# A state-space block and a feed-forward net on one core: the first three groups' dt and dt*x are spread by TensorE products instead of DRAM round trips, with a fourth dt slot and reordered loads

**Profile.** One profiled execution on the slowest core, in us unless ns is written; L12 is line 12 of the kernel. 1 busy time (PEld: TensorE's weight loads), 2 busy tenths in 40 slices (PEclk: granted clock), 3 DMA queues, 4 the chain that ended last, 5 costly groups with the idle time before them and its releaser, 6 DMA issues.

```text
span 1135.6 us, 12707 instructions
## 1 busy us (share of the span) xinstructions
PE 998.2 (88%) x3744; PEld 427.3 (38%) x3744; DVE 999.5 (88%) x1438; ACT 894.7 (79%) x1255; POOL 859.3 (76%) x515
## 2 busy tenths in 40 slices
PE   4346699999999998998999999999999999998897
PEld 1112234343343434344343434434343433434343
DVE  1499999999999999999999999999999999999611
ACT  4386689988888887988888998888889898887331
POOL 1276786988889796877979798888979788888640
PEclk8677699999999999999999999999999999999999
DMA  4989679494959779393977949395976939395000
GB/s 114 221 232 234 133 179 212 114 242 96 244 111 231 166 170 231 80 244 84 234 160 173 227 107 245 94 250 110 219 180 164 235 94 244 81 243 124 9 10 10
DMA packets 65845, 186.01 MB, mean 164 GB/s; under 512 B 9968, under 2 KB 29424, under 8 KB 49392
## 3 DMA queue, kind: packets, MB, share of 16 engines
q1 hardware_dynamic: 65248, 184.89, 69.7%
q10 hardware_dynamic: 528, 0.32, 0.1%
HBM read 163.15 MB, written 22.02 MB: 163 GB/s over the span
## 4 chain that ended last, share of the span: by engine, by line
ACT 48%; PE 19%; DMA 17%; issue 8%; DVE 6%; SPq 1%; POOL 1%; ACTq 0%; DVEq 0%; POOLq 0%
ACT dA L422 19%; DMA dtr<-scr_dt 13%; PE G L784 5%; PE G L762 4%; ACT L491 4%; PE G L769 3%; ACT hid L491 3%; DVE hb L659 3%; DMA xdr<-scr_xd 2%; PE Y L753 2%; ACT dts L470 2%; ACT soft L470 2%; DMA xT_sb<-xT_d 2%; ACT soft L473 2%; ACT L422 2%
## 5 line engine op out<-in xcount | busy, mean ns | idle before, releaser
L357 POOL TENSOR_TENSOR pb<-hb,crep 128x1024 f32<-128x1024 f32 x256 | 603.2, 2364 | 155.4 <-DVE hb L659 147.5
L659 DVE TENSOR_TENSOR_SCAN hb<-dA,U 128x512 f32<-128x512 f32 x512 | 594.4, 1203 | 0.0
L422 ACT ACTIVATE dA<-dtr,negA 128x510 f32<-128x510 f32 x512 | 333.6, 710 | 84.9 <-DMA dtr<-scr_dt 70.5
L652 DVE TENSOR_TENSOR U<-X,xdr 128x512 f32<-128x512 f32 x512 | 326.9, 685 | 30.9 <-DMA xdr<-scr_xd 17.9
L762 PE MATMUL G<-hid,h_sb 128*128 128x512 f32 x512 | 234.5, 602 | 21.8 <-ACT g L491 21.0
L762 PE MATMUL G<-g,h_sb 128*128 128x512 f32 x512 | 234.3, 601 | 0.0
L753 PE MATMUL Y<-pb,sel_sb 128*32 128x512 f32 x1024 | 141.6, 626 | 23.6 <-POOL pb L357 23.6
L762 PEld LDWEIGHTS G<-hid,h_sb 128*128 128x128 f32 x512 | 93.5, 190 | 160.6 <-issue 124.5
L762 PEld LDWEIGHTS G<-g,h_sb 128*128 128x128 f32 x512 | 93.3, 189 | 138.3 <-issue 136.5
L399 POOL TENSOR_TENSOR hid<-hid,g 128x512 f32<-128x512 f32 x64 | 81.0, 1276 | 26.8 <-ACT g L573 26.2
L784 PE MATMUL G<-w_sb,hid 128*128 128x128 f32 x480 | 61.9, 291 | 23.6 <-ACT hid L491 23.6
(11 more groups left out here) (99 smaller groups left out, 997.8 us busy)
## 6 DMA issues: line engine op xcount, KB each, us to landing
dtr<-scr_dt SPq DMA_DIRECT2D x64, 1024.0 KB, 9.8
xdr<-scr_xd SPq DMA_DIRECT2D x64, 1024.0 KB, 12.3
brep<-scr_rows SPq DMA_DIRECT2D x32, 256.0 KB, 10.1
crep<-scr_rows SPq DMA_DIRECT2D x32, 256.0 KB, 10.5
scr_dt<-dts SPq DMA_DIRECT2D x128, 64.0 KB, 2.5
scr_xd<-xds SPq DMA_DIRECT2D x128, 64.0 KB, 3.5
xT_sb<-xT_d SPq DMA_DIRECT2D x16, 256.0 KB, 7.2
xtok_sb<-xtok_d SPq DMA_DIRECT2D x16, 256.0 KB, 10.0
```

The costliest lines, as they stand in the source:

```text
L357: nc.gpsimd.tensor_tensor(pb[:, qs:qs + 2, :], hb[:, hs:hs + 2, :], crep[:, b % 2, g:g + 1, :].to_broadcast([P, 2, TB]), ALU.mult).then_in ...
L422: nc.scalar.activation(halves(dA[:, u % DA_RING, :])[:, :, 1:SEQ], halves(dtr[:, slot, q, :])[:, :, 1:SEQ], ACT.Exp, scale=negA[:, u:u + 1 ...
L652: nc.vector.tensor_tensor(U[i][:], X[:], xdr[:, slot, q + i, :], ALU.mult).then_inc(s_u, 1)
L659: nc.vector.tensor_tensor_scan(hb[:, 2 * (v % H_PAIRS) + i, :], dA[:, u % DA_RING, :], U[i][:], 0.0, ALU.mult, ALU.add).then_inc(s_h, 1)
```

**Old kernel.**

- time, median of 3 runs: 1142.07 us (1138.49 to 1145.43)
- the profiled execution's own time, its span: 1137.36 us, 1135.6 us
- VectorE busy: 999.5 us, 88% of the span
- TensorE busy: 998.2 us, 88%
- ScalarE busy: 894.7 us, 79%
- GpSimd busy: 859.3 us, 76%
- VectorE busy in 0-30 / 30-50 / 50-70 / 70-90 us: 4.09 / 7.03 / 19.93 / 20.00 us
- VectorE busy in 217-284 / 284-352 us: 64.96 / 65.79 us
- DMA: GB/s in 0-30 / 30-50 / 50-70 / 70-90 / 90-120 us: 120 / 216 / 285 / 175 / 235
- loads `dtr`, `xdr`: issue to landing, median of 64: 9.8 us, 12.3 us

**Computes.**

```python
xz = x @ W_in.T
x_ssm, z = split(xz, 2)                       # 256 channels each
x_ssm = silu(conv1d_causal(x_ssm, conv_w, 4 taps) + conv_b)
proj = x_ssm @ W_x.T                          # B (16), C (16), one dt input
dt = softplus(proj[..., -1:] * W_dt[:, 0] + b_dt)
A = -exp(A_log)
def step(h, (dt_t, B_t, C_t, x_t)):           # over the 256 steps
    dA = exp(dt_t[..., None] * A)
    h = dA * h + (x_t * dt_t)[..., None] * B_t[:, None, :]
    y = einsum('bdn,bn->bd', h, C_t)
y = (ys + x_ssm * D) * silu(z)
x = layernorm(x + y @ W_out.T)
```

**Modification.** For groups 0 to 2 of block 0, dt and dt*x are no longer read from slots. A new constant `rep` repeats each channel over eight partitions by a product on TensorE, first of dt into one of four PSUM banks (G0, G1, G2, Y1), from which ScalarE makes dA, then of dt*x into the same bank, from which VectorE makes U with `brep` in place of X. Block 0 then loads three parities instead of four. There are four `dtr` slots instead of three; `soft` shares memory with `xds`. In each later block both dt loads of the first channel half are issued together, ahead of B, and the dt*x load comes after B. Block 1's x has its own space (`x1T`) and an early load, and block 0's z projection and block 1's first projections come later. The product with the diagonal of D remains.

```diff
-SLOTS = 3
+DT_SLOTS, XD_SLOTS = LOADS, 3
...
-        BROWS0, BDT0 = U[1][:], G2
+        BROWS0, BDT0 = U[1][:], U[0][:]
+
+        BREP = (G0, G1, G2, Y1)
...
+        def by_product(b, k):
+
+            return b == 0 and k < 3
+
+        def load_of(b, k):
 
             c, i = divmod(k, GROUPS // NC)
-            return c, i % PARITIES, i < PARITIES
+            return c, i % PARITIES, k == 3 if b == 0 and c == 0 else i < PARITIES
...
             load_xT(0)
+            sp.dma_start(rep_sb[:], rep).then_inc(s_rep, 16)
...
+            load_xT(1)
...
+            spread_B(0, 1)
             sp.wait_ge(s_dts[0], 16 * GT)
-            spread_steps(0, 0, 0, scr_dt, dtr, s_dtr)
+            spread_steps(0, 0, 1, scr_dt, dtr, s_dtr)
             sp.wait_ge(s_xds[0], 16 * GT)
-            spread_steps(0, 0, 0, scr_xd, xdr, s_xdr)
-            spread_steps(0, 0, 1, scr_dt, dtr, s_dtr)
             spread_steps(0, 0, 1, scr_xd, xdr, s_xdr)
-            spread_B(0, 1)
-            spread_C(0, (1,))
-            sp.wait_ge(s_z, 2)
-            load_xT(1)
...
@@ in run(j), the SP queue @@
                     sp.wait_ge(s_dts[0], 16 * GT * (A + 1))
                     sp.wait_ge(s_dA, TILES * j + 4 * GT)
-                    spread_steps(A, 0, 0, scr_dt, dtr, s_dtr)
-                    sp.wait_ge(s_dt, 2 * A + 2)
-                    store_steps(A, 1, scr_dt, dts, s_dts)
+                    for e in range(PARITIES):
+                        spread_steps(A, 0, e, scr_dt, dtr, s_dtr)
+                    sp.wait_ge(s_store, 16 * NT * (A + 1))
+                    spread_B(A, 0)
                     sp.wait_ge(s_xds[0], 16 * GT * (A + 1))
                     sp.wait_ge(s_u, TILES * j + 4 * GT)
                     spread_steps(A, 0, 0, scr_xd, xdr, s_xdr)
+                    spread_C(A, (0,))
+                    sp.wait_ge(s_dt, 2 * A + 2)
+                    store_steps(A, 1, scr_dt, dts, s_dts)
...
-                    sp.wait_ge(s_dA, TILES * j + 7 * GT)
-                    spread_steps(A, 0, 1, scr_dt, dtr, s_dtr)
...
@@ ScalarE, decay(b, u) @@
+                if by_product(b, k):
+                    act.wait_ge(s_rdt, u + 1)
...
-                nc.scalar.activation(halves(dA[:, u % DA_RING, :])[:, :, 1:SEQ], halves(dtr[:, slot, q, :])[:, :, 1:SEQ],
+                nc.scalar.activation(halves(dA[:, u % DA_RING, :])[:, :, 1:SEQ], halves(BREP[q] if by_product(b, k) else dtr[:, slot, q, :])[:, :, 1:SEQ],
...
@@ ScalarE, before the first block @@
-            copy_z(0, 0)
-            copy_z(0, 1)
-            fill_X(0, 0)
             act.wait_ge(s_aneg, 1)
             act.wait_ge(s_zero, 3)
-            for u in range(AHEAD):
+            for u in range(2):
+                decay(0, u)
+            fill_X(0, 0)
+            for u in range(2, AHEAD):
                 decay(0, u)
...
@@ VectorE @@
-                            nc.vector.tensor_tensor(U[i][:], X[:], xdr[:, slot, q + i, :], ALU.mult).then_inc(s_u, 1)
+                            if by_product(j, k):
+                                dve.wait_ge(s_rxd, 2 * v + i + 1)
+                                nc.vector.tensor_tensor(U[i][:], BREP[q + i], brep[:, states_of(k), :], ALU.mult).then_inc(s_u, 1)
+                            else:
+                                nc.vector.tensor_tensor(U[i][:], X[:], xdr[:, slot, q + i, :], ALU.mult).then_inc(s_u, 1)
...
-                    if v == 1 and j == 0:
+                    if v == 4 and j == 0:
                         taps(1)
...
@@ TensorE @@
+            def replicate(e, q, x, s_o):
+                rows32 = slice(q * 2 * SD, (q + 1) * 2 * SD)
+                nc.tensor.matmul(BREP[q], rep_sb[rows32, e, :], x[rows32, 0, :], start=True, stop=True,
+                                 skip_group_check=True, tile_position=(q * 2 * SD, 0)).then_inc(s_o, 1)
...
             dt_proj(0)
-            pe.wait_ge(s_pre0, 4)
-            z_proj(0, 0)
-            pe.wait_ge(s_zc, 1)
-            z_proj(0, 1)
+            pe.wait_ge(s_rep, 16)
+            pe.wait_ge(s_dt, 1)
+            for q in range(GT):
+                replicate(0, q, dts, s_rdt)
+            pe.wait_ge(s_xd, 1)
+            for k in range(3):
+                for q in range(GT):
+                    pe.wait_ge(s_dA, GT * k + q + 1)
+                    replicate(k % PARITIES, q, xds, s_rxd)
+                for q in range(GT) if k < 2 else ():
+                    pe.wait_ge(s_u, GT * k + q + 1)
+                    replicate(1 - k % PARITIES, q, dts, s_rdt)
...
-                    if v == 0 and j == 0:
-                        pe.wait_ge(s_xT, 16 * 2)
-                        pe.wait_ge(s_tap, 3)
+                    if v == 1 and j == 0:
+                        pe.wait_ge(s_u, 3 * GT - 3)
                         in_proj(1)
+                        pe.wait_ge(s_u, 3 * GT - 2)
                         in_conv(1)
+                        pe.wait_ge(s_u, 3 * GT - 1)
+                        z_proj(0, 0)
```

More of the change, by code:

```diff
@@ L45, in states_of, with build @@
     return (0, 0, 1, 1, 1, 1, 0, 0)[k]
-def build(nc, xT, xtok, win, wx, chp, alog, cwrow, sel, wout, w1, w2, h1, h2, w3, scales, w3s, ident_in, out):
+def build(nc, xT, xtok, win, wx, chp, alog, cwrow, sel, rep, wout, w1, w2, h1, h2, w3, scales, w3s, ident_in, out):
     with ExitStack() as ctx:
@@ L72, in build @@
         sel_sb = sb("sel_sb", [P, PARITIES, 2 * SD])
+        rep_sb = sb("rep_sb", [P, PARITIES, P])
         diagD = sb("diagD", [P, NC, P])
@@ L83, in build @@
         rows = sb("rows", [P, P])
-        soft = sb("soft", [P, NC, TB])
         dts = sb("dts", [P, NC, TB])
         xds = sb("xds", [P, NC, TB])
+        soft = xds
         brep = sb("brep", [P, NG, TB])
         crep = sb("crep", [P, 2, NG, TB])
-        dtr = sb("dtr", [P, SLOTS, GT, TB])
-        xdr = sb("xdr", [P, SLOTS, GT, TB])
+        dtr = sb("dtr", [P, DT_SLOTS, GT, TB])
+        xdr = sb("xdr", [P, XD_SLOTS, GT, TB])
         dA = sb("dA", [P, DA_RING, TB])
@@ L122, in build @@
                                                   sem("s_weights"))
-        s_alog, s_cw, s_wc1, s_sel, s_diag = sem("s_alog"), sem("s_cw"), sem("s_wc1"), sem("s_sel"), sem("s_diag")
+        s_alog, s_cw, s_wc1, s_sel, s_diag, s_rep = sem("s_alog"), sem("s_cw"), sem("s_wc1"), sem("s_sel"), sem("s_diag"), sem("s_rep")
         s_zero, s_aexp, s_aneg, s_w3s = sem("s_zero"), sem("s_aexp"), sem("s_aneg"), sem("s_w3s")
@@ L126, in build @@
         s_dt0, s_xd0 = sem("s_dt0"), sem("s_xd0")
-        s_xT, s_xtok = sem("s_xT"), sem("s_xtok")
+        s_xT, s_xT1, s_xtok = sem("s_xT"), sem("s_xT1"), sem("s_xtok")
         s_ip, s_conv0, s_tap, s_c1, s_xs = sem("s_ip"), sem("s_conv0"), sem("s_tap"), sem("s_c1"), sem("s_xs")
@@ L136, in build @@
         s_xds = [sem(f"s_xds{c}") for c in range(NC)]
-        s_dtr = [sem(f"s_dtr{i}") for i in range(SLOTS)]
-        s_xdr = [sem(f"s_xdr{i}") for i in range(SLOTS)]
+        s_dtr = [sem(f"s_dtr{i}") for i in range(DT_SLOTS)]
+        s_xdr = [sem(f"s_xdr{i}") for i in range(XD_SLOTS)]
+        s_rdt, s_rxd = sem("s_rdt"), sem("s_rxd")
         s_X, s_start = sem("s_X"), sem("s_start")
@@ L154, in flat, with x_of @@
             return x.rearrange("p a b -> p (a b)")
+        def x_of(b):
+            return x1T[:] if b == 1 else xT_sb[:]
         def tile_of(x, t):
@@ L182, in rows_of, with slot_of, loads_up_to @@
             return scr_rows[b % 2, :, t * P:(t + 1) * P]
-        def load_of(k):
+        def by_product(b, k):
+            return b == 0 and k < 3
+        def load_of(b, k):
             c, i = divmod(k, GROUPS // NC)
-            return c, i % PARITIES, i < PARITIES
+            return c, i % PARITIES, k == 3 if b == 0 and c == 0 else i < PARITIES
         def group_no(b, c, e):
             return LOADS * b + PARITIES * c + e
-        def slot_of(b, k):
-            c, e, _ = load_of(k)
-            return group_no(b, c, e) % SLOTS
+        def slot_of(b, k, slots):
+            c, e, _ = load_of(b, k)
+            return group_no(b, c, e) % slots
+        def loads_up_to(b, k, slots):
+            c, e, _ = load_of(b, k)
+            n = group_no(b, c, e)
+            return n // slots + (0 if n % slots == 0 else 1)
         def rounds(run):
@@ L207, in load_xT @@
             def load_xT(b):
-                sp.dma_start(xT_sb[:], xT[:, bass.ts(b, TB)]).then_inc(s_xT, 16)
+                sp.dma_start(x_of(b), xT[:, bass.ts(b, TB)]).then_inc(s_xT1 if b == 1 else s_xT, 16)
             def store_rows(b, ts):
@@ L231, in spread_steps @@
             def spread_steps(b, c, e, scr, o, s_o):
-                slot = group_no(b, c, e) % SLOTS
+                slot = group_no(b, c, e) % len(s_o)
                 piece = scr[b % 2, c, e].rearrange("d q t -> d (q t)")
@@ L266, in _ @@
             store_steps(0, 1, scr_xd, xds, s_xds)
+            spread_C(0, (1,))
             sp.wait_ge(s_dts[1], 16 * GT)
@@ L270, in _ @@
             spread_steps(0, 1, 0, scr_xd, xdr, s_xdr)
```

(89 more changed lines are left out.)

**Predicted.** The prediction took VectorE to bound the kernel, with savings only at the start: 18.5 us gained less 7.5 us given back, 11 us saved, giving 1131 us, range 1121 to 1139.

**Effect.** Faster: a run takes 3.5% less time than it did.

The changed kernel takes 1100.72 us (median of 4 runs, 1100.00 to 1101.01) against 1140.28 us of the kernel before beside it: a ratio of 0.965, 95% interval 0.9607 to 0.9693. That is 39.6 us less. The profiled execution has a span of 1098.8 us, 36.8 us less.

The account below looks back on a forecast made before the run.

Parts of the forecast that it names:

- The step that failed: Middle of the kernel: four dt slots shorten ScalarE's waits, which VectorE does not feel; no gain was counted for this.
- the holes of VectorE in the middle: After the start: VectorE's few idle gaps come from sums and refills that the change keeps; no saving was counted there.
- The feared loss: Later blocks: dt*x load behind B lands 1.5 us late in 15 blocks, losing 22 us, about 1153 us; slower: chance 0.06.
- 18.5 us gained: Start: the first U 10.4 us earlier, and the 8.09 us wait before block 1's convolution taps gone.
- 7.5 given back: Against the start's gain: 4 us for products on VectorE's path, 1 us for moved taps, 2.5 us for loads.
- The first product of VectorE: Block 0: the first U near 24.5 us instead of 34.88 us, 10.4 us earlier.
- The stall of 8.09 us: Before the second block's convolution taps: VectorE's wait should vanish, as x loads early and three groups need no loads.
- the 4 us for products that would hold VectorE back: First three groups: twenty more products on VectorE's path, exposed at the two group changes, cost 4 us.
- the 1 us for moved taps: Start: 1 us given back for the convolution taps that the change moves.
- the 2.5 us for loads: Start: 2.5 us given back because loads are pressed into a shorter start.

**Why the prediction was wrong: the main gain came from a wait that was called free.**

The forecast was 1131 us (1121 to 1139), 11 us saved and all of it at the start. The measured time is 1100.7 us, 39.6 us saved.

**The main cause.** ScalarE no longer waits for loads in the later blocks: before, 60.3 us of the stretch from 100 to 1030 us went into waits for the spread dt (56.5 us) and for B (3.8 us); after, 0.5 us. Two edits do this together. A fourth dt slot lets both dt loads of the next block's first half go out early; the small load of B, put ahead of a 1 MB load of dt*x in the queue, still lands in time for the refill of X, ScalarE's copy of B. With these two edits alone in the kernel before, the time fell from 1141.2 to 1117.3 us (ratio 0.9789), ScalarE's waits for loads to 0.2 us, and VectorE's waits for X and for Y, the sums over the states, from 32.7 to 3.0 us. Neither does it alone. The kernel before with the fourth slot alone became slower, 1153.6 us, with ScalarE waiting 76.8 us for B; the change with B put back behind dt*x took 1128.0 us, and the change with three dt slots 1135.1 us, with ScalarE waiting 58.0 us for B and 55.9 us for dt.

All eight kernels measured fit this. In the three in which ScalarE waits about 56 us for dt, VectorE waits 16 to 21 us for Y and 13 to 15 us for X. In the two in which ScalarE waits 58 to 77 us for B, VectorE waits 37 to 48 us for X. In the three in which it waits for neither (under 1 us), VectorE waits 0.7 us for X and 1 to 2 us for Y. In the five kernels with late loads VectorE is idle 39 to 54 us of the 930; in the other three, 17 to 24 us.

**The step that failed** is the sentence that the four dt slots shorten ScalarE's waits, "which VectorE does not feel", with its ground, that the holes of VectorE in the middle come from sums and refills that the change keeps. The holes were real, 19.7 us before gates and 13.0 us before products with X, and the sums and refills are indeed kept. But those waits name only the last link. In 19 of the 20 places where VectorE waited for X, the refill began the moment ScalarE was done with the softplus steps or decays ahead of it: ScalarE was behind with its work, after 56.5 us of waits for dt. With ScalarE in time, the refill fits behind the two scans (2.32 us), and VectorE's waits for Y and X fall from 32.7 to 2.2 us. That the 13.0 us were a price of the refill itself was not so. By which way ScalarE's delay reaches Y is not shown. TensorE had stood 41.4 us for gelus of ScalarE, and 13.9 us after; but with slot and order alone in the kernel before it still stood 23.4 us for them, 18.5 of these for the gelus `g` as before, and VectorE waited only 2.3 us for Y. So the waits for `g` are not the way.

**The feared loss had the wrong sign.** The strongest way to a slower time was that the dt*x load, now behind B, lands late in 15 blocks. VectorE did wait for it in 14 places of the long stretch, 11.0 us together. But with B put back behind dt*x those 11.0 us go and the change takes 27 us more: ScalarE then waits 58.0 us for B, and VectorE 37.3 us for X where it was 0.7.

**The start was right in its sum, and part of that was luck.** For the new start, in which products on TensorE spread dt and dt*x for the first three groups, the forecast was 18.5 us gained less 7.5 given back, 11 us. Measured on the traces up to the first product of block 1 it is 14.4 less 4.2, 10.2 us, and the new start alone, with the later blocks as before, saved 10.8 us. The first product of VectorE came at 25.39 us (forecast 24.5), so 9.5 us instead of 10.4. The stall of 8.09 us did not vanish: 3.2 us of waits are left, so it gave 4.9. Of the give-backs, the 4 us for products that would hold VectorE back were far off: between 25.4 and 42 us it was busy for all but 0.15 us, at the 1.2 GHz level of the clock, because products of 32 rows overlap (four in 2.68 us, where one of 128 rows took 2.08). Up to the first gate only 0.4 us goes back: 40.2 us pass from the first product to the first gate, 3.2 of them waits; before, 44.7 with 8.1. Another 3.8 us, which the 1 us for moved taps and the 2.5 us for loads named only in part, go back between the first gate and block 1: VectorE waits 2.48 us for a refill of X, which comes late because ScalarE's work of block 0 is now pressed together without a pause from 54.3 to 79.9 us, and 1.07 us for a dt*x load. The two errors, 4.1 us too much gained and 3.3 us too much given back, nearly cancel.

**The moved gelu** was not in the forecast. With it back in its place the change takes 1108.6 us (ratio 0.9744 against 0.965 of the change), so it is worth some 8 to 10 us once the slot and the order are there; the waits that changed are TensorE's for gelus (24.4 against 13.9 us) and VectorE's for dt*x (15.6 against 11.0 us). Why the latter grew is not shown.

On their own the start and the slot with the order saved 10.8 and 24.0 us. Together, in the change with the gelu back, they saved 29.9 us, 5 less than their sum; the rest of the 39.6 us, some 10 us, is the gelu's. Runs of the kernel before lie between 1134.6 and 1145.4 us, so a few us of this stay uncertain.

**What to carry to other kernels.**

Idle time of an engine off the critical path is free only as long as nothing stands behind it in its queue that the bound engine needs. When the bound engine waits in many short pieces for two helpers, look at what those helpers had waited for before, even if their own share of busy time is far below the bound engine's. And when a buffer is added so that large loads go out earlier, check what small load now stands behind them: here the slot alone cost 1.4%, and with B moved ahead it gained 2.1%.

**What the runs showed of the hardware.**

Loads that one engine issues back to back share the queue's pace, and a small one behind large ones is late by about what they take. The load of B for a block's first half (256 KB, 15 of them in each kernel) took from issue to landing 7.3 to 8.7 us where one 1 MB load was issued just ahead of it (the change with three dt slots), 11.5 to 12.7 us behind two (the change) and 15.4 to 16.7 us behind three (the change with dt*x ahead of B): about 4 us for each MB. The Trainium skill, "DMA: Bandwidth & Descriptors", section "Queues, rings and completion order", says that descriptors are consumed in ring order on each DMA engine; these times agree.

Products of 32 rows on different row groups overlap even when they are issued one by one behind semaphores. Four took 2.68 us together at the 1.2 GHz level, where one of 128 rows took 2.08 us, and 1.14 us at the 2.4 GHz level, where one of 128 rows took 1.02 us.
